# C rows and some B rows brought by broadcasting transfers, and half of du x B on GpSimd in 11 of 16 pairs

## The diff under test

Both C rows of every pair now reach all partitions by one transfer from DRAM (`c_dram`, written by a small transfer from a ScalarE copy of the 32 rows), into one of three buffers, and no longer by two matmuls and a ScalarE copy. In the 11 pairs of `POOL_SHARES` VectorE computes `dbu` of the first state of the pair only (128x512), and GpSimd that of the second, from a B row that a transfer spreads over the partitions (`bbc`). The loads of the four later weight packs are issued between the C transfers. The key parts of the cross attention go to their slots in 16 transfers instead of 32, all keys in one tile, and the scores of the last 26 keys (padded to 32) are four matmuls of 32 columns of weights instead of two of 64. The new functions are complete in the diff; waits and tile declarations that only follow from it are left out.

```diff
 BC_BANK = (3, 7)
 GATE_BANK = (4, 7)
 B_BANK = (0, 6)
-C_BANK = 1
+C_BUFS = 3
+POOL_SHARES = (2, 3, 5, 6, 7, 9, 10, 11, 13, 14, 15)
 DA_BANK = (2, 3)
 Y_BANK = (4, 5)
 MIX_BANK = 4
...
                                               ("absu", "expu", "lnu", "relu_u", "delta", "du"))
         dbu = sb("dbu", [P, 2, 2, DH, S])
         hst = sb("hst", [P, NS, DH, S])
-        cbc = sb("cbc", [P, 2, 2, S])
+        cbc = sb("cbc", [P, C_BUFS, 2, S])
+        bbc = sb("bbc", [P, 2, S])
+        c_rows = sb("c_rows", [32, S])
+        c_dram = nc.dram_tensor("c_dram", (NB, 32, S), F32).ap()
         hc = sb("hc", [P, 2, 2, DH, S])
         yg = sb("yg", [P, DH, S])
         rest = yg
...
             ops.tensor_tensor(prob[:, at:at + k, 0:P], prob[:, at:at + k, 0:P], over.to_broadcast([P, k, P]),
                               ALU.mult).then_inc(s["weights_ready%d" % (n >= POOL_WEIGHTS)], 1)
 
+        def c_landed(eng, p):
+
+            eng.wait_ge(s["c_ready%d" % (p % C_BUFS)], 16 * (p // C_BUFS + 1))
+
         def weighed(eng, n):
 
             if n in SHARED_UNITS:
...
             xv = x_d.rearrange("(t p) d -> p t d", p=P)
             for b in range(NB):
                 sp.dma_start(x_res[:, b * TT:(b + 1) * TT, :], xv[:, b * TT:(b + 1) * TT, :]).then_inc(s["ld_x%d" % b], 16)
-            for pk in ("first", "inner", "mixer", "xatt", "soft", "moe0", "linatt", "moe1"):
+
+            def load(pk):
                 sp.dma_start(w[pk]["all"][:, :], pack_d[pk]).then_inc(s["ld_" + pk], 16)
+
+            for pk in ("first", "inner", "mixer", "xatt"):
+                load(pk)
                 if pk == "mixer":
                     sp.dma_start(valid[:, :], valid_d).then_inc(s["ld_valid"], 16)
                     sp.dma_start(mask_i[:, 0, :, :], mask_d).then_inc(s["ld_mask"], 16)
                     sp.dma_start(mask_i[:, 1, :, :], maskr_d).then_inc(s["ld_mask"], 16)
 
 
+            def store_rows(b):
+
+                sp.wait_ge(s["rows_copied"], b + 1)
+                sp.dma_start(c_dram[b], c_rows[:, :]).then_inc(s["rows_stored"], 16)
+
+            def spread_b(p):
+
+                b, i = divmod(p, PAIRS)
+                n = POOL_SHARES.index(p)
+                if n >= 2:
+                    sp.wait_ge(s["share_ready"], n - 1)
+                sp.dma_start(bbc[:, n % 2, :], c_dram[b, 2 * i + 1:2 * i + 2].to_broadcast([P, S])
+                             ).then_inc(s["b_ready%d" % (n % 2)], 16)
+
+            def spread_c(p):
+
+                b, i = divmod(p, PAIRS)
+                if i == 0:
+                    sp.wait_ge(s["rows_stored"], 16 * (b + 1))
+                if p in POOL_SHARES:
+                    spread_b(p)
+                if p >= C_BUFS:
+                    sp.wait_ge(s["hc_ready"], p - C_BUFS + 1)
+                sp.dma_start(cbc[:, p % C_BUFS].rearrange("p k t -> p (k t)"),
+                             c_dram[b, NS + 2 * i:NS + 2 * i + 2].rearrange("(o k) t -> o (k t)", o=1)
+                             .to_broadcast([P, 2 * S])).then_inc(s["c_ready%d" % (p % C_BUFS)], 16)
+
+            store_rows(0)
+            for p in range(C_BUFS):
+                spread_c(p)
+            for n, pk in enumerate(("soft", "moe0", "linatt", "moe1")):
+                load(pk)
+                spread_c(C_BUFS + n)
+            store_rows(1)
+            spread_c(C_BUFS + 4)
             sp.wait_ge(s["xk_low"], 1)
-            sp.wait_ge(s["kz_zeroed"], 2)
+            sp.wait_ge(s["kz_zeroed"], 1)
             for slot, (_, k) in enumerate(SLOTS):
+                spread_c(C_BUFS + 5 + slot)
                 for j in range(2):
                     at = SLOT * slot + HD * j
-                    rows = slice(DK * j, DK * (j + 1))
-                    sp.dma_start(kz[at:at + HD, j], kparts[rows, k, 0:P]).then_inc(s["xk_slots"], 16)
-                    sp.dma_start(kz_last[at:at + HD, :, j, :], kparts[rows, k, P:KPAD]).then_inc(s["xk_slots"], 16)
+                    sp.dma_start(kz[at:at + HD, j], kparts[DK * j:DK * (j + 1), k, :]).then_inc(s["xk_slots"], 16)
             for b in range(NB):
                 for slot, (q, _) in enumerate(SLOTS):
                     sp.wait_ge(s[("xq_high", "xq_middle", "xq_low")[q]], b + 1)
...
                                     ALU.is_equal).then_inc(s["keep_ready"], 1)
             masked_rows(0)
 
+            def share(p):
+
+                b, n = p // PAIRS, POOL_SHARES.index(p)
+                pool.wait_ge(s["du_ready"], b + 1)
+                pool.wait_ge(s["h_ready"], 2 * (p - 1))
+                pool.wait_ge(s["b_ready%d" % (n % 2)], 16 * (n // 2 + 1))
+                nc.gpsimd.tensor_tensor(dbu[:, p % 2, 1], du[:, b], bbc[:, n % 2:n % 2 + 1, :].to_broadcast([P, DH, S]),
+                                        ALU.mult).then_inc(s["share_ready"], 1)
+
             def weigh(p):
 
                 pool.wait_ge(s["h_ready"], 2 * p + 2)
-                pool.wait_ge(s["c_ready"], p + 1)
+                c_landed(pool, p)
                 if p >= 2:
                     pool.wait_ge(s["y_added"], p - 1)
                 i = p % PAIRS
...
 
                     for k in range(2):
                         nc.gpsimd.tensor_tensor(hc[:, p % 2, k], hst[:, 2 * i + k],
-                                                cbc[:, p % 2, k:k + 1, :].to_broadcast([P, DH, S]),
+                                                cbc[:, p % C_BUFS, k:k + 1, :].to_broadcast([P, DH, S]),
                                                 ALU.mult).then_inc(s["first_hc_ready" if k == 0 else "hc_ready"], 1)
                     return
                 nc.gpsimd.tensor_tensor(hc[:, p % 2], hst[:, 2 * i:2 * i + 2],
-                                        cbc[:, p % 2].rearrange("p k (o t) -> p k o t", o=1)
+                                        cbc[:, p % C_BUFS].rearrange("p k (o t) -> p k o t", o=1)
                                         .to_broadcast([P, 2, DH, S]), ALU.mult).then_inc(s["hc_ready"], 1)
 
 
             for p in range(NB * PAIRS - 1):
                 weigh(p)
+                if p + 2 in POOL_SHARES:
+                    share(p + 2)
                 if p == 0:
                     masked_rows(1)
                     split_keys()
...
 
             def less_high(b):
                 dve.wait_ge(s["part_hi"], b + 1)
+                if b:
+                    dve.wait_ge(s["rows_copied"], b + 1)
                 v.tensor_tensor(rest[0:96, b, :], ps[0:96, BC_BANK[b], 0:S], parts[0:96, b, :],
                                 ALU.subtract).then_inc(s["rest_ready"], 1)
 
...
                 if p >= 2:
                     dve.wait_ge(s["h_ready"], 2 * (p - 1))
                 b = p // PAIRS
+                if p in POOL_SHARES:
+                    v.tensor_tensor(dbu[:, p % 2, 0], du[:, b], ps[:, B_BANK[p % 2], 0:S]
+                                    .rearrange("p (o t) -> p o t", o=1)
+                                    .to_broadcast([P, DH, S]), ALU.mult).then_inc(s["dbu_ready"], 1)
+                    return
                 v.tensor_tensor(dbu[:, p % 2], du[:, b].rearrange("p (o a) t -> p o a t", o=1)
                                 .to_broadcast([P, 2, DH, S]),
                                 ps[:, B_BANK[p % 2], :].rearrange("p (k o t) -> p k o t", k=2, o=1)
...
                 b, i = divmod(p, PAIRS)
                 n = 2 * i + k
                 dve.wait_ge(s["dbu_ready"], p + 1)
+                if k and p in POOL_SHARES:
+                    dve.wait_ge(s["share_ready"], POOL_SHARES.index(p) + 1)
                 dve.wait_ge(s["da_ready"], 2 * p + k + 1)
                 if b:
                     dve.wait_ge(s["hc_ready"], p - PAIRS + 1)
...
                 act.wait_ge(s["ssm_psum"], b + 1)
                 a.copy(parts[0:96, b, :], ps[0:96, BC_BANK[b], 0:S]).then_inc(s["part_hi"], 1)
 
+            def rows_copied(b):
+
+                act.wait_ge(s["ssm_psum"], b + 1)
+                if b == 0:
+                    act.wait_ge(s["rest_ready"], 1)
+                else:
+                    act.wait_ge(s["rows_stored"], 16)
+                a.copy(c_rows[:, :], ps[0:32, BC_BANK[b], 0:S]).then_inc(s["rows_copied"], 1)
+
             def step_abs(b):
                 act.wait_ge(s["dt_psum"], b + 1)
                 for dh in range(DH):
...
             high_part(0)
             step_exp(0)
             step_square(0)
+            rows_copied(0)
             step_relu(0)
             step_log(0)
             act.wait_ge(s["consts"], 1)
...
                     ins = a.activation(ps[:, DA_BANK[k], half_cols(dh)], delta[:, b, dh, :], ACT.Exp,
                                        scale=acol[:, dh, n:n + 1])
                 ins.then_inc(s["da_ready"], 1)
-
-            def rows_c(p):
-                act.wait_ge(s["c_psum"], p + 1)
-                if p >= 2:
-                    act.wait_ge(s["hc_ready"], p - 1)
-                a.copy(cbc[:, p % 2].rearrange("p k t -> p (k t)"), ps[:, C_BANK, :]).then_inc(s["c_ready"], 1)
 
```

(34 more changed lines are left out.)

## What the kernel has to compute

```python
ssm_in = x_conv @ W_xproj.T
B_ssm = ssm_in[..., 1:1 + d_state]      # one row over time for each of 16 states
C_ssm = ssm_in[..., 1 + d_state:]       # the same
deltaA = jnp.exp(delta[..., None] * A)
deltaB_u = delta[..., None] * B_ssm[:, :, None, :] * x_conv[..., None]
h = dA * h + dBu                        # over time
y = jnp.einsum('bds,bs->bd', h, c)      # sum over the states of h * C
```

## The kernel as it stood

| | before |
|---|---|
| median of 3 runs | 203.84 us |
| profiled execution: time | 204.64 us |
| profiled execution: span of the slowest core | 202.9 us |
| TensorE busy | 166.7 us (82%) |
| VectorE busy | 143.7 us (71%) |
| ScalarE busy | 107.8 us (53%) |
| GpSimd busy | 74.1 us (37%) |
| chain that ended last: TensorE / VectorE / issue / ScalarE / GpSimd | 38% / 28% / 12% / 12% / 4% |

### Its profile

How to read it: one execution, slowest core, us unless ns; L and a number is a source line. 1 busy time by engine, 2 the same in 40 slices (tenths; PEclk the granted TensorE clock), 3 DMA queues, 4 the chain that set the end, 5 groups by cost and what they waited for, 6 DMA issues and landing times.

```text
span 202.9 us, 2757 instructions; the slowest of 8 cores (197.7 to 202.9 us)
## 1 busy us (share of the span) xinstructions
PE 166.7 (82%) x890; PEld 97.8 (48%) x890; DVE 143.7 (71%) x321; ACT 107.8 (53%) x279; POOL 74.1 (37%) x71
## 2 busy tenths in 40 slices
PE   7689654897599768999739879889599999789993
PEld 2366431344354434654314554355264797445940
DVE  4677999999999999996596448976952006246435
ACT  2159975946559538899944066405725540119200
POOL 2126036757446965583262015723322000018010
PEclk9889699579969996999975997999966999999999
DMA  5799930000000000021000210000000000000000
GB/s 78 220 344 316 326 137 3 2 0 12 16 16 16 5 0 0 3 59 49 0 0 0 75 32 0 0 3 2 0 0 0 3 0 0 3 0 0 3 0 13
DMA packets 6893, 8.81 MB, mean 43 GB/s; under 512 B 2912, under 2 KB 5728, under 8 KB 6624
## 3 DMA queue, kind: packets, MB, share of 16 engines
q1 hardware_dynamic: 6880, 8.65, 14.4%
HBM read 7.20 MB, written 0.07 MB: 36 GB/s over the span
## 4 chain that ended last, share of the span: by engine, by line
PE 38%; DVE 28%; issue 12%; ACT 12%; POOL 4%; DMA 3%; SPq 1%; POOLq 0%; DVEq 0%; ACTq 0%
PE ps L1363 36%; DVE hst L715 10%; ACT ps L1132 3%; DMA w_inner<-pack_inner 3%; DVE xn L576 2%; ACT expu L1173 2%; DVE parts L630 2%; PE ps L1371 1%; DVE relu_u L845 1%; POOL rstd L412 1%; POOL att L350 1%; DVE dbu L701 1%; DVE oT L873 1%; DVE hc L939 1%; DVE stat L561 1%
## 5 line engine op out<-in xcount | busy, mean ns | idle before, releaser
L489 POOL TENSOR_TENSOR hc<-hst,cbc 128x1024 f32<-128x1024 f32 x14 | 33.0, 2359 | 31.3 <-DVE hst L715 31.3
L1363 PE MATMUL ps<-hc,w_first 128*128 128x512 f32 x64 | 35.4, 684 | 2.3 <-POOL hc L489 2.3
L1132 ACT ACTIVATE ps<-delta,acol 128x256 f32<-128x256 f32 x64 | 27.3, 469 | 12.2 <-DVE hst L715 12.2
L412 POOL TENSOR_TENSOR rstd<-veps,mhalf 128x2 f32<-128x2 f32 x10 | 7.4, 739 | 57.6 <-DVE veps L571 57.6
L715 DVE TENSOR_TENSOR_SCAN hst<-ps,hst,dbu 128x256 f32<-128x256 f32 x32 | 21.4, 731 | 0.5 <-issue 0.4
L701 DVE TENSOR_TENSOR dbu<-du,ps 128x1024 f32<-128x1024 f32 x16 | 19.5, 1219 | 1.3
L1363 PE MATMUL ps<-parts,pickb 96*128 96x256 bf16 x64 | 11.5, 286 | 10.5 <-ACT cbc L1140 10.4
L715 DVE TENSOR_TENSOR_SCAN hst<-ps,dbu 128x256 f32<-128x256 f32 x32 | 19.8, 672 | 0.0
L1363 PEld LDWEIGHTS ps<-hc,w_first 128*128 128x128 f32 x64 | 12.4, 209 | 14.2 <-issue 10.0
L1363 PE MATMUL ps<-parts 128*128 128x512 bf16 x52 | 14.8, 425 | 1.2 <-DVE parts L584 1.2
L1363 PEld LDWEIGHTS ps<-parts,pickb 96*128 96x128 bf16 x64 | 5.7, 101 | 17.4 <-ACT cbc L1140 12.6
(11 more groups left out here) (221 smaller groups left out, 341.4 us busy)
## 6 DMA issues: line engine op xcount, KB each, us to landing
w_soft<-pack_soft SPq DMA_DIRECT2D x1, 2060.0 KB, 17.5
w_xatt<-pack_xatt SPq DMA_DIRECT2D x1, 1041.0 KB, 11.1
q_slots<-qparts SPq DMA_DIRECT2D x16, 64.0 KB, 2.6
w_linatt<-pack_linatt SPq DMA_DIRECT2D x1, 897.0 KB, 19.6
w_moe<-pack_moe SPq DMA_DIRECT2D x1, 588.0 KB, 18.2
w_moe<-pack_moe SPq DMA_DIRECT2D x1, 580.0 KB, 19.6
w_mixer<-pack_mixer SPq DMA_DIRECT2D x1, 520.0 KB, 7.5
w_inner<-pack_inner SPq DMA_DIRECT2D x1, 512.0 KB, 6.2
```

The costliest lines, as they stand in the source:

```text
L412: nc.gpsimd.tensor_tensor(rstd[:, b, :], veps[:, b, :], mhalf[:, :], ALU.pow).then_inc(s["rstd_ready"], 1)
L489: nc.gpsimd.tensor_tensor(hc[:, p % 2], hst[:, 2 * i:2 * i + 2], cbc[:, p % 2].rearrange("p k (o t) -> p k o t", o=1) .to_broadcast([P, 2, ...
L1132: ins = a.activation(ps[:, DA_BANK[k], half_cols(dh)], delta[:, b, dh, :], ACT.Exp, scale=acol[:, dh, n:n + 1])
L1363: return nc.tensor.matmul(out, lhsT, rhs, start=start, stop=stop, **kw)
```

## Forecast, written ahead of the run

The prediction took VectorE to set the scan's pace. It summed -2.8 (first half), -2.0 (second half), -0.5 (copies and matmuls) and +0.8 (scores) to -4.5 us, forecasting 199.5 us, between 196.3 and 203.8 us.

## Measured

The edit cost 1.2% of the run time.

| | before | changed |
|---|---|---|
| median | 204.21 us (4 runs) | 206.01 us (4 runs) |
| ratio, 95% interval | | 1.0123 [1.0068, 1.0179] |
| profiled execution: time, span | 204.64, 202.9 us | 205.89, 203.9 us |
| TensorE / VectorE busy | 166.7 / 143.7 us | 161.6 / 141.4 us |
| ScalarE / GpSimd busy | 107.8 / 74.1 us | 100.3 / 88.3 us |

The kernel became 1.2% slower, where 2.1% faster was forecast. Three engines have less to do, and GpSimd has 14.2 us more.

A forecast was written before the change was run, and what follows sets the result against it.

The forecast's parts named there:

- VectorE sets the pace of the scan: In the scan, VectorE was taken as the limit, busy 9.6 to 9.8 of every 10 us between 60 and 90 us.
- VectorE should save about 0.6 us each, 6.6 us in all: In 11 scan pairs, halving dbu, which costs 1.22 us, was to save VectorE this much.
- The price of a share on GpSimd: In 11 scan pairs, each share was to take GpSimd some 1.18 us, bringing it to 3.54 us in such a pair.
- In the first half GpSimd has room, and I count 2.8 us saved: In pairs 2, 3, 5, 6 and 7, GpSimd was to have room for the shares, saving 2.8 us.
- In the second half I count 2.0 of the possible 3.6 us: In the second half, six pairs were to add 7.1 us to GpSimd, making it nearly full and saving only 2.0 us.
- The 0.5 us for copies and matmuls: Dropped ScalarE copies and C matmuls might give back 0.5 us where ScalarE comes late to a decay or queries' sums.
- The C transfers should not be waited for: In the scan, C transfers issued two to three pairs ahead were expected to cause no waiting.
- The scores' extra matmuls at +0.8 us: Behind the scan, 16 more small matmuls in the scores were to add 0.8 us.
- The rival: TensorE at the lower clock more often and GpSimd's shares late in most pairs: 205 us; no separate chance given.

The follow-up runs named there:

- shares alone: The changed kernel with C rows spread by TensorE and copied by ScalarE as before, its 11 GpSimd shares kept: 205.28 us, ratio 1.0071 to the kernel before.

## Review

### Why the prediction was wrong

The main cause: work was moved to GpSimd that ran at the same moment as VectorE's operations on SBUF tensors, and it cost VectorE more than it gave back. With the shares of pairs 5 and 6, the two that ran in or just ahead of such operations, given back to VectorE, the kernel took 203.70 us in place of 206.01 us, though VectorE had 1.06 us more to do.

What all eleven shares cost in the whole time is less sure. With none of them the first half of the scan was back at its old length, but the kernel took 205.36 us (four executions, from 203.53 to 206.63 us). "First half" is pairs 0 to 7 of the scan and "second half" pairs 8 to 15; their times are medians of the eight cores.

- The forecast held that VectorE sets the pace of the scan before the change: right. With ScalarE's 9.3 us of copies and TensorE's C matmuls gone and no shares, the first half took 36.11 us, as before, and the second 31.08 us, before 30.71.
- "VectorE should save about 0.6 us each, 6.6 us in all": slightly too large. An operation of 128x1024 took 1.22 us and one of 128x512 took 0.69 us, so 0.53 us each, 5.8 us in all.
- The price of a share on GpSimd, 1.18 us each and 13 us in all: too small, 1.31 us each, 14.4 us in all.
- "In the first half GpSimd has room, and I count 2.8 us saved": this is the step that failed first. The room was counted as busy time, and not by what runs at the same moment: a meeting of the two engines was put at nothing. VectorE makes delta and du of the second half of time, five operations on two SBUF tensors each, between the scans of the first half. When they met GpSimd's products and shares, the engines took turns: one operation of 0.69 us took 2.71 us, and ended 0.54 us behind the product that GpSimd was at. And the sum of the five went from 3.41 to 6.68 us. Two casts of the bf16 parts, which met a share and the row masking behind it, went from 1.22 to 2.12 us. That is 3.3 + 0.9 = 4.2 us more, against 3.2 us less for the six half products that VectorE is spared in this stretch (pairs 2, 3, 5, 6, 7 and 9). VectorE's busy time in the first half rose by about this difference, from 35.02 to 36.18 us. The stretch grew by 1.9 us, from 36.11 to 37.99 us; the other 0.7 us is waiting of VectorE, 0.5 us of it before `dbu` of pair 2. Without shares the five steps took 3.41 us again, and the first half 36.11 us.
- "In the second half I count 2.0 of the possible 3.6 us": it gave nothing, 30.98 us with the shares against 31.08 us without any. VectorE's busy time there fell from 29.72 to 27.12 us (five half products), and GpSimd's rose from 21.23 to 28.96 us, 93% of the stage. The forecast did see a nearly full engine and took off 1.6 us for it; it cost the whole gain. The shift of the next norm and the first query subtraction came late in GpSimd's queue, ScalarE waited for them with the next decays behind them, and VectorE idled 1.85 and 2.36 us on the slowest core. When these operations were put ahead in the queue, those two waits went to 0 and 0.19 us, and others came, at ScalarE and TensorE; the time did not fall. That the fullness of GpSimd, and no other thing, holds this stage is read from the traces and was not shown by taking work from it.
- The 0.5 us for copies and matmuls "beside the path": they shortened neither half of the scan. The stretch from its end to the first silu weights fell from 5.59 to 4.84 us with the whole change, to 5.44 us without shares, and to 5.32 us with the shares but the C rows made in the old way. So neither part alone gives the 0.75 us, and its mechanism is open.
- "The C transfers should not be waited for": right, no product with C waited for one. The B rows were waited for, 2.6 us in all on the slowest core and nothing to 2.4 us on the others. The 1.50 us in the first half came from a B row issued right behind a weight load of 897 KB, and it pushed GpSimd's product of pair 4 further onto VectorE's steps. With the C rows made in the old way no share waited and the steps still took 5.96 us, so these waits stand for 0.7 of the steps' 3.3 us.
- The scores' extra matmuls at +0.8 us: no such cost is seen. From the first silu weights to the end took 103.22 us, before 103.71 us, with 100.2 to 104.7 us on single cores.
- The rival named the lower TensorE clock and late shares, 205 us. The size came near, by another way in the main: the mean granted clock of all cores did fall (last section), but VectorE waited for no share in the first half, where the time was lost.

Against the stages, the time rose by more. The four stages changed by 1.9 + 0.3 - 0.75 - 0.5, about 1 us, and the start before the first scan was 0.4 us shorter in the profiled execution of the changed kernel; the medians differ by 1.8 us. The profiled execution of the kernel before had a low clock for that kernel (mean of its cores 0.916, and 0.934 over all its executions). Over all executions that the comparison uses, a core took 200.0 us on average (88 cores), and 201.7 us in the changed kernel (32 cores), which is 1.7 us more.

### What to carry to other kernels

Before work goes from VectorE to GpSimd, lay the two timelines over each other: which of VectorE's operations read two SBUF tensors, and what will GpSimd be doing at that moment. Operations with one operand in PSUM, as the scans and `dbu` here, kept their length beside a busy GpSimd, and the steps on SBUF tensors grew up to four times. And be slow to fill a queue that feeds others in order: here, at 9 to 10 us of work in 10, small operations in it were waited for by other engines, and 2.6 us less work on VectorE shortened the stage by nothing. Share work where the queue has slack, and where a late transfer does not move the share onto such an operation.

### What the runs showed of the hardware

A cast of 32x256 from SBUF to SBUF on VectorE, with one input, also grew: on the slowest core a pair of them took 0.58 us with GpSimd idle (at 17.06 us of the span), and 2.12 us beside a share and a row masking:

```profile
17.06 0.58 DVE L687 CAST parts<-yg 32x256 bf16<-32x256 f32 x2
...
30.38 2.12 DVE L687 CAST parts<-yg 32x256 bf16<-32x256 f32 x2
```

The Trainium skill, in "SBUF — State Buffer", section "SBUF: two separate sides", counts VectorE's operations in a mode that uses both ports among those that take the lock. These two lines would agree with it if the cast runs in such a mode, which no row here shows.

The span of a core goes with its granted clock: over the same executions of all kernels here, a core whose clock was lower by 0.01 than its kernel's mean took 0.64 us more. The mean was 0.934 in the kernel before, 0.923 in the changed one, 0.924 without shares and 0.922 with shares alone. An estimate at one clock (0.925, by that slope) gives mean spans of 200.6 us before, 201.6 us changed, 200.6 us without shares, 201.6 us with shares alone and 199.8 us with shares 5 and 6 dropped. By this the C transfers are neutral, all eleven shares cost 1 us, and the loss sits in the two whose work met VectorE's steps: with the other nine the kernel is faster than with none. The figure without shares rests on two executions, whose mean spans were 200.1 and 201.3 us, so a difference of 1 us from it is not sure.

Why the clock fell is open, even where TensorE kept its C matmuls. In the profiled executions, one of each kernel, the granted clock (mean of eight cores) was 0.79 between 25 and 61 us in the changed kernel and 0.85 in the one before, and 0.99 against 0.94 between 61 and 92 us. With shares 5 and 6 dropped it was 0.80 in the first of these stretches, and that kernel was the fastest, so this fall alone does not make the loss.

On the slowest core a broadcasting transfer of 256 KB took 4.8 us from issue to landing in the median, and one of 128 KB took 5.3 us, more than the larger one. The transfers of 128 KB took from 3.4 to 14.9 us. All of them share one queue with the key parts and the weight loads; that a transfer's time depends on what stands ahead of it fits these numbers and was not tested.
